# Later loads of the feed-forward and output weights, and later merging and rounding of them, in a two-layer transformer kernel

**Profiler page.** One profiled execution on the slowest core, in us unless ns is written; L12 is line 12 of the kernel. 1 busy time (PEld: TensorE's weight loads), 2 busy tenths in 40 slices (PEclk: granted clock), 3 DMA queues, 4 the chain that ended last, 5 costly groups with the idle time before them and its releaser, 6 DMA issues. The chain is left out here.

```text
span 1145.9 us, 23007 instructions
## 1 busy us (share of the span) xinstructions
PE 1072.2 (94%) x7400; PEld 929.1 (81%) x7400; DVE 715.4 (62%) x2246; ACT 644.5 (56%) x1504; POOL 641.7 (56%) x774
## 2 busy tenths in 40 slices
PE   4888898788999999999999999999999998999995
PEld 3556676568789999999999999999999876888884
DVE  4787778856565666666666566565665764443345
ACT  3587777847566666565675675666656554111112
POOL 2588888966535634544454463464445665544445
PEclk9798999979999999999999999999999999999998
DMA  7322222010101101101110010110110001101101
GB/s 235 95 79 69 75 77 66 30 56 1 37 1 56 38 2 55 37 0 55 37 42 13 37 55 0 37 55 0 37 55 2 1 1 55 56 28 55 55 1 74
DMA packets 28233, 50.38 MB, mean 44 GB/s; under 512 B 4211, under 2 KB 15361, under 8 KB 27267
## 3 DMA queue, kind: packets, MB, share of 16 engines
q1 hardware_dynamic: 27552, 49.26, 13.2%
q10 hardware_dynamic: 614, 0.29, 0.1%
HBM read 44.10 MB, written 5.24 MB: 43 GB/s over the span
## 5 line engine op out<-in xcount | busy, mean ns | idle before, releaser
L200 PE MATMUL bank<-XT_hi,w_hi 128*128 128x256 f32 x768 | 218.9, 285 | 0.0
L202 PE MATMUL bank<-XT_hi,w_lo 128*128 128x256 f32 x768 | 216.6, 282 | 0.0
L201 PE MATMUL bank<-XT_lo,w_hi 128*128 128x256 f32 x768 | 215.3, 280 | 0.0
L1751 ACT ACTIVATE prob<-prob,neg_max 128x128 f32<-128x128 f32 (+1 forms) x256 | 113.3, 445 | 58.1 <-DVE neg_max L1940 58.1
L200 PEld LDWEIGHTS bank<-XT_hi,w_hi 128*128 128x128 f32 x768 | 144.9, 189 | 0.0
L201 PEld LDWEIGHTS bank<-XT_lo,w_hi 128*128 128x128 f32 x768 | 144.7, 188 | 0.0
L202 PEld LDWEIGHTS bank<-XT_hi,w_lo 128*128 128x128 f32 x768 | 144.6, 188 | 0.0
L2136 POOL TENSOR_SCALAR prob<-prob,row_inv 128x128 f32<-128x128 f32 (+1 forms) x256 | 137.0, 554 | 1.0 <-DVE row_inv L1948 1.0
L2128 POOL TENSOR_TENSOR q_rot<-q_rot,sin 128x512 f32<-128x512 f32 x64 | 82.7, 1293 | 81.9 <-ACT q_rot L1718 81.9
L461 POOL TENSOR_TENSOR prob_lo<-prob,prob_hi 128x768 f16<-128x768 f32 x64 | 105.4, 1648 | 10.9 <-ACT prob_hi L619 10.7
L200 PE MATMUL bank<-wo_hi,oT_hi 128*128 128x512 f32 x256 | 106.4, 416 | 2.8 <-DVE q_sum L1916 2.1
(11 more groups left out here) (197 smaller groups left out, 3226.5 us busy)
## 6 DMA issues: line engine op xcount, KB each, us to landing
ffn_raw<-in_ffn_w_dram SPq DMA_DIRECT2D x11, 768.0 KB, 4.3
wo_raw<-in_wo_dram SPq DMA_DIRECT2D x8, 1024.0 KB, 4.8
w_raw<-in_w_dram SPq DMA_DIRECT2D x7, 1024.0 KB, 5.9
q_aug<-q_bounce SPq DMA_DIRECT2D x48, 128.0 KB, 2.6
w_raw<-in_w_dram SPq DMA_DIRECT2D x7, 512.0 KB, 4.1
q_bounce<-q_stage SPq DMA_DIRECT2D x16, 192.0 KB, 2.1
out_dram<-X SPq DMA_DIRECT2D x8, 256.0 KB, 2.0
X<-in_x_dram SPq DMA_DIRECT2D x3, 512.0 KB, 6.2
```

What stands on the lines that cost most here:

```text
L200: pe.matmul(out, lh, rh, start=first, stop=False)
L201: pe.matmul(out, lh, rl, start=False, stop=False)
L202: return pe.matmul(out, ll, rh, start=False, stop=last)
L1751: act.activation(prob[:, h, c0:c1], prob[:, h, c0:c1], ACT.Exp, bias=neg_max[:, h, qb:qb + 1], scale=-1.0, accum_out=row_sum[:, h, qb:qb + ...
```

**Starting point.**

| | before |
|---|---|
| median of three runs | 1141.37 us |
| the profiled execution's own time | 1147.69 us |
| its span in the trace | 1145.9 us |
| TensorE matmul busy | 1072.2 us (94%) |
| VectorE busy | 715.4 us (62%) |
| ScalarE busy | 644.5 us (56%) |
| GpSimd busy | 641.7 us (56%) |
| mean granted TensorE clock | 0.969 |

**Task.**

```
x = x + LN(attn0(LN(x)))      # 32 heads of 16, one key/value head, ALiBi, causal
x = x + LN(lin0(LN(x)))
x = x + LN(attn1(LN(x)))      # 32 query heads of 128, 8 key/value heads, RoPE, causal
x = x + LN(swiglu1(LN(x)))    # 512 -> 1376 -> 512

attn0: q = h @ Wq; k, v = split(h @ Wkv); softmax(q k^T * s + bias, causal) @ v; ... @ Wo
lin0:  out = h @ W^T + bias
       xa  = einsum('bsd,erd->ebsr', h, A)           # 16 adapters of rank 16
       out + einsum('ebsr,eor,e->bso', xa, Bf, coeffs * scales)
```

**Patch.** The loads of the linear layer's weight `wf_raw`, of the adapters and of the output weight `wo_raw`, and of the input rows of batches 2 and 3, take other places in SyncE's program, with semaphores of their own. The gates are made in step 4 of the first batch and no longer in step 0, the four merges on TensorE in steps 6, 10, 11, 12 and no longer in 2, 6, 10, 12, with the two banks exchanged, and the output weight is rounded in steps 11 to 14 (ScalarE) and 12 to 15 (GpSimd) and no longer in 1, 3, 5, 7 and 2, 4, 6, 8. In the first batch VectorE takes the rest of query tile 3 in step 1 and no longer in step 0.

```diff
-    x_in = [sem(f"x_in_{n}") for n in ("tile0", "tile1", "rest")]
-    kv_q0_in, q_x1_in, wo_in, wf_in, small_in = sems("kv_q0_in q_x1_in wo_in wf_in small_in")
+    x_in = [sem(f"x_in_{n}") for n in ("tile0", "tile1", "batch2", "batch3")]
+    kv_q0_in, q_x1_in, wo_in, wf_in, adapters_in, small_in = sems("kv_q0_in q_x1_in wo_in wf_in adapters_in small_in")
     w_hi, qkv_lo, out_lo = sems("w0_hi qkv0_lo out0_lo")
...
         sp.dma_start(X[:, BT:2 * BT, :], rows[:, BT:2 * BT, :]).then_inc(q_x1_in, 16)
-        sp.dma_start(wf_raw[:, :, :], tiled("wf0")).then_inc(wf_in, 16)
-        sp.dma_start(a_raw[:, :, :], tiled("a0")).then_inc(wf_in, 16)
-        sp.dma_start(bf_raw[:, :, :], tiled("bf0")).then_inc(wf_in, 16)
         send_q(sp, 0, 0)
         place_q(sp, 0, 0)
-        sp.dma_start(wo_raw[:, :, :], tiled("wo0")).then_inc(wo_in, 16)
         send_q(sp, 0, 1)
         place_q(sp, 0, 1)
-        for b in range(2, NB):
-            sp.dma_start(X[:, b * BT:(b + 1) * BT, :], rows[:, b * BT:(b + 1) * BT, :]).then_inc(x_in[2], 16)
+        sp.dma_start(X[:, 2 * BT:3 * BT, :], rows[:, 2 * BT:3 * BT, :]).then_inc(x_in[2], 16)
+        sp.dma_start(a_raw[:, :, :], tiled("a0")).then_inc(adapters_in, 16)
+        sp.dma_start(bf_raw[:, :, :], tiled("bf0")).then_inc(adapters_in, 16)
         for i in range(END):
...
                 place_q(sp, b, 2)
+            if b == 0 and s == 2:
+                sp.dma_start(wf_raw[:, :, :], tiled("wf0")).then_inc(wf_in, 16)
             if within(b) and s == 5:
                 place_q(sp, b, 3)
+            if b == 0 and s == 5:
+                sp.dma_start(wo_raw[:, :, :], tiled("wo0")).then_inc(wo_in, 16)
+                sp.dma_start(X[:, 3 * BT:4 * BT, :], rows[:, 3 * BT:4 * BT, :]).then_inc(x_in[3], 16)
             ahead["sync"](sp, b, s)
...
             pool_q_lo(pl, b, 2 + s)
-        if b == 0 and s in (2, 4, 6, 8):
-            pool_wo_lo(pl, s // 2 - 1)
+        if b == 0 and s in (12, 13, 14, 15):
+            pool_wo_lo(pl, s - 12)
         if b == 1 and s in (2, 4, 6, 8):
...
             act_exp(act, p, 1)
-        if b == 0 and s in (1, 3, 5, 7):
-            act_wo_hi(act, s // 2)
+        if b == 0 and s in (11, 12, 13, 14):
+            act_wo_hi(act, s - 11)
         if b == 1 and s in (1, 3, 5, 7):
...
-        dve.wait_ge(wf_in, 48)
+        dve.wait_ge(adapters_in, 32)
         dve.tensor_tensor(gate_p[:, :], gate_w[:, 0, :], gate_w[:, 1, :], ALU.mult).then_inc(gates_done, 1)
...
+        if k == 0:
+            dve.wait_ge(wf_in, 16)
         dve.wait_ge(adapters_done, k + 1)
-        dve.tensor_tensor(wf_raw[:, k, :], ps[6 + k % 2][:, :], wf_raw[:, k, :], ALU.add).then_inc(w_eff_done, 1)
+        dve.tensor_tensor(wf_raw[:, k, :], ps[7 - k % 2][:, :], wf_raw[:, k, :], ALU.add).then_inc(w_eff_done, 1)
...
             dve_q(dve, b + 1, 2)
-        if within(b) and s == 0:
+        if within(b) and s == (0 if b else 1):
             dve_q(dve, b, 3)
-        if b == 0 and s in (3, 7, 11, 13):
-            dve_merge(dve, (3, 7, 11, 13).index(s))
+        if b == 0 and s in (7, 11, 12, 13):
+            dve_merge(dve, (7, 11, 12, 13).index(s))
         ahead["vector"](dve, b, s)
...
             ln3.moments(dve, (b - 1) * BT)
-        if b == 0 and s == 0:
+        if b == 0 and s == 4:
             dve_gates(dve)
...
             t = (s - 3) // 4
-            if b == 0 and t == 0:
-                dve.wait_ge(x_in[2], 16 * (NB - 2))
+            if t == 0:
+                dve.wait_ge(x_in[b + 2], 16)
             ln1.stats(dve, (b + 2) * BT + t, xrow(b + 2, t))
...
         for r in range(ER):
-            last = pe.matmul(ps[6 + k % 2][:, :], a_raw[:, r, k * P:(k + 1) * P], bf_raw[:, r, :], start=(r == 0), stop=(r == ER - 1))
+            last = pe.matmul(ps[7 - k % 2][:, :], a_raw[:, r, k * P:(k + 1) * P], bf_raw[:, r, :], start=(r == 0), stop=(r == ER - 1))
         last.then_inc(adapters_done, 1)
...
             pe_ffn(pe, b - 2, 0, s - 2)
-        if b == 0 and s == 2:
-            pe.wait_ge(q_rest_out, 3)
-            pe_merge(pe, 0)
         if within(b + 1) and s == 5:
...
             else:
-                pe.wait_ge(w_eff_done, 1)
+                pe.wait_ge(q_rest_out, 3)
             pe_kv(pe, b + 1, E0)
...
             pe.wait_ge(q_rest_out, JT + 1)
+            pe_merge(pe, 1)
+        if b == 0 and s == 11:
+            pe.wait_ge(q_rest_out, JT + 2)
             pe_merge(pe, 2)
...
             else:
-                pe.wait_ge(w_eff_done, 3)
+                pe.wait_ge(w_eff_done, 4)
             pe_q(pe, b + 1, 2)
...
             pe.wait_ge(xT_lo, BT + 2)
-            pe_merge(pe, 1)
+            pe_merge(pe, 0)
         if within(b + 1) and s == 9:
...
             else:
-                pe.wait_ge(w_eff_done, 2)
+                pe.wait_ge(w_eff_done, 1)
             pe_q(pe, b + 1, 1)
...
         if b == 0 and s == 12:
-            pe.wait_ge(q_rest_out, JT + 2)
+            pe.wait_ge(w_eff_done, 2)
             pe_merge(pe, 3)
...
             else:
-                pe.wait_ge(w_eff_done, 4)
+                pe.wait_ge(w_eff_done, 3)
             pe_q(pe, b + 1, 3)
```

**After the run.** The edit hardly moved the run time (+0.36%).

| | before | after |
|---|---|---|
| median of 20 runs each | 1141.22 us | 1147.72 us |
| ratio | | 1.0036, 95% interval 1.002 to 1.0053 |
| span of the profiled execution | 1145.9 us | 1148.3 us |
| its own time | 1147.69 us | 1150.07 us |
| mean granted TensorE clock | 0.969 | 0.967 |

By the recorded ratio the kernel became slower by 0.36%, about 4.1 us. The medians alone are 6.5 us apart and the means 4.4 us (1146.43 against 1142.04 us): of the 20 runs after the change 7 lie between 1141.75 and 1143.78 us and 13 between 1145.43 and 1150.93 us, and the median falls among the 13. Each profiled execution lies above its kernel's median, so their spans, 2.4 us apart, are compared with care; a second trace of each kernel follows in the experiments.

A forecast was written before the change was run, and what follows sets the result against it. Transfers, not TensorE, were taken to set the pace in the opening of layer 0's pipeline. A gain of about 4 us less 1.5 us given back made -2.5 us, so 1139 us, with 1132 to 1144 us as the range.

The forecast's parts named there:

- The first step: Opening of layer 0: no bulk load ahead of query tile 1, first masks not waiting for tile 3; TensorE's 4.86 us go.
- The step that failed: Opening: the first late matmul, at 41.17 us before, would start at about 37 us, a gain of about 4 us.
- both bulk loads: Opening: batch 2's input rows with the adapters ahead of tile 2, linear weight ahead of first rows; part of 4.86 us lost.
- The give-back: Later steps: GpSimd's rounding in steps 12 to 15 and the merge in step 11 cost 1.5 us in all.
- GpSimd's rounding in full steps: Steps 12 to 15: four roundings, 5.1 us, cost about 1.8 us net, some of it hidden behind TensorE.
- the merge moved to step 11: The merge leaving step 2 takes TensorE time in step 11; counted within the 1.5 us, no size of its own.
- The prediction's way to a slower kernel: Amid the steps, bulk loads hold rows of maxima and query tiles about 5 us; with GpSimd's extra work, 1145 us.
- The sum: Opening gain and later give-back together: -4 + 1.5, or -2.5 us, on a chain the rest of the kernel follows.

The follow-up runs named there:

- an undisturbed trace: Second trace of the kernel before, no edit: span 1136.4 us; that run measured 1143.39 us, ratio 1.0003 (0.9984 to 1.0021).
- a second chip: The changed kernel again, no edit, against the kernel before on the same chip: 1144.64 us against 1142.62 us, ratio 1.0012 (0.9987 to 1.0038).

**Why the prediction was wrong.**

The kernel was forecast 2.5 us faster, at 1139 us (1132 to 1144); it measured 1147.72 us against 1141.22 us, a ratio of 1.0036 (1.002 to 1.0053). It is slower because the opening gained nothing (the finished rows of maxima stood in SyncE's program behind query tile 2's way through HBM and behind 1 MB of weight), while the work moved out of the opening cost 2.3 us in steps that are full.

The first step held: with no bulk ahead of query tile 1, the masks no longer wait. TensorE's wait for the second pair of scores fell from 4.86 to 0.57 us, and the first rows of maxima were ready at 29.4 us in place of 35.2 us.

The step that failed is the estimate that the first late matmul, the one that waits for the first rows of maxima and on which all later steps hang, would start at about 37 us, a gain of 4 us. It started at 41.51 us, and at 41.23 us in a second trace, where the kernel before has 41.17 and 40.51 us: no gain, but 0.3 and 0.7 us lost in the two pairs of traces. The prediction had seen both bulk loads that now stand ahead of the rows, and priced them too low. It also took the 4.86 us of TensorE's stall as what could be won, where the rows are issued by SyncE, which placed tile 1 only 2.7 us earlier than before (24.38 against 27.07 us) and sent tile 2 only 2.4 us earlier. Query tile 2 then took 6.3 us into HBM behind 1.5 MB, nearly as it had taken 6.0 us behind 1 MB before; SyncE stood at it with the rows, finished at 29.4 us, behind it, and issued them from 36.2 us on, 1.6 us earlier than before. The linear weight's megabyte, issued just ahead of them, then held the late matmul 2.5 us more.

That this order is the main cause of the missing gain was shown by turning it: with the rows issued ahead of the placing of tile 2 and of the weight, and nothing else changed from the changed kernel, the late matmul started at 34.92 us and the kernel took 1139.23 us, 0.9953 (0.9929 to 0.9978) of before and 5.6 us less than the changed kernel on that chip. With the weight alone behind the rows it started at 39.01 us. The 6.6 us are thus 2.5 us of weight and 4.1 us of tile 2. By the Trainium skill, DMA: Bandwidth & Descriptors, section "Queues, rings and completion order", each DMA engine takes the descriptors of one ring in ring order; the traces agree as to the rows, which landed about 1.1 us after their last issue without the megabyte ahead and about 3 us after it (38.5 to 41.5 us) with it. The larger share, tile 2's, was SyncE standing at a wait, which shows in the times of issue.

The give-back was forecast at 1.5 us, for GpSimd's rounding in full steps and for the merge moved to step 11. The mechanism held, the size was too small and its parts were differently weighted: from the ninth to the twentieth step the changed kernel took 30.08 and 30.06 us, and the kernel before 27.78 us in an undisturbed trace, 2.3 us less (29.32 us in another, in which rows of maxima came 1.35 us late). Of the 2.3 us the merge has 1.27 us: with the merges moved alone, steps 9 to 16 took 20.03 us as with the whole change, against 18.76 us, while the rounding moved alone left them at 18.77 us. The other 1.03 us come in steps 16 to 20 (10.05 against 9.02 us), where the merges alone cost nothing (9.03 us) and TensorE waits 1.05 us for GpSimd, with the whole change as with the rounding moved alone. By itself, neither part moved the time by what could be measured (rounding 0.9999, 0.9974 to 1.0024; merges 1.0003, 0.9984 to 1.0022).

The prediction's way to a slower kernel, that the bulk loads amid the steps hold up rows and tiles and that GpSimd's extra work comes in full steps, is what took place, at the first rows of maxima; the forecast should have leaned to it. What it left out is that the kernel before already had this hold: its tile 2 took 6.0 us too, but its rows were finished only at 35.2 us and stood for 2.6 us, where the rows of the changed kernel, finished at 29.4 us, stood for 6.8 us. The change did not so much bring the hold as fail to remove it. The sum with the measured terms: no gain but a loss of 0.3 to 0.7 us in the opening, and a give-back of 2.3 us, so 2.6 to 3.0 us slower, within the 2.3 to 6.0 us that the interval of 20 runs each allows; a second chip gave 1.0012 (0.9987 to 1.0038). What is missing to the recorded 4.1 us stays open. A part may lie between the first late matmul and the ninth step, a stretch that took 14.3 and 14.0 us before and 15.3 and 14.7 us with the change. But the granted clock was low for some of it in every one of the four traces, and by different amounts, so the runs do not part the change's share from the clock's. Two executions of one program differ by 7.9 us (changed) and 9.5 us (before), in part by stretches where the granted clock of one is lower, and no run here settled whether the change makes such stretches likelier: on one chip the mean granted clock was 0.9724 over 12 executions of the changed kernel and 0.9742 over 32 of the kernel before, a difference within the noise (+-0.0026).

**What to carry to other kernels.**

When a stall is removed from a pipeline, look for the next event that all engines need (here the first rows of maxima) and ask what stands ahead of it in the issuing engine's program, waits included, and not only how many bytes. A small transfer on which a stage hangs goes ahead of every wait for something that is wanted later, and ahead of bulk. Work that moves out of an opening where engines idle must go where its engine has room: a merge of 2 us cost 1.3 us on a full TensorE, and four roundings cost 1 us, seen mostly where TensorE next needed GpSimd.

**What was not expected of the hardware.**

A tile of 192 KB took 2.1 us into HBM with little else under way (sent at 16.93, next issue at 19.00 us, in the changed kernel), 6.0 us behind 1 MB (30.07 to 36.07 us, in the kernel before) and 6.3 us behind 1.5 MB. Two traces of an unchanged program differed by 9.5 us in 1140. The clock fell to half (a granted 0.50) after stalls of TensorE: it was 0.50 from 29 to 41 us in the changed kernel, in which TensorE did little and then nothing from 33 us on. But whether a later stretch ran at the full 2.4 GHz or at 1.2 GHz varied from one execution to the next: the same projection's matmuls took 0.41 us in one and 0.28 us in the other, behind the same stall of 8.5 to 8.7 us. The Trainium skill, TensorE: Matmul & The Clock Gate, part 1, says of the start of a kernel that the number of matmuls at the low clock varies from run to run; the traces here show the like in the middle of one.
